# A bidirectional decay scan feeding a ternary feed-forward block: the scan stage rebuilt as a cascade with a residual division, and the down projections of the last two batches in two float32r parts

**Profiler page.** How to read it: one execution, slowest core, us unless ns; L and a number is a source line. 1 busy time by engine, 2 the same in 40 slices (tenths; PEclk the granted TensorE clock), 3 DMA queues, 4 the chain that set the end, 5 groups by cost and what they waited for, 6 DMA issues and landing times. The chain is left out here.

```text
span 86.9 us, 886 instructions
## 1 busy us (share of the span) xinstructions
PE 45.4 (52%) x272; PEld 40.6 (47%) x272; DVE 75.9 (87%) x96; ACT 42.7 (49%) x72; POOL 45.5 (52%) x44
## 2 busy tenths in 40 slices
PE   0000000000000999700049999991999999999940
PEld 0000000000000899600037778981787899999930
DVE  0078999999998999999999999999998799898760
ACT  5058859109203910397069609744924966453000
POOL 4009999999993502567039774730524044842300
PEclk9999999999999999997555599999579999999999
DMA  0889999200000000000000000030000001200033
GB/s 27 226 138 386 412 407 384 76 0 0 0 0 0 0 0 8 0 0 0 8 0 11 0 0 0 0 121 4 0 0 0 0 0 43 85 0 0 4 119 123
DMA packets 2455, 5.61 MB, mean 65 GB/s; under 512 B 400, under 2 KB 784, under 8 KB 2320
## 3 DMA queue, kind: packets, MB, share of 16 engines
q1 hardware_dynamic: 2304, 5.38, 18.0%
q10 hardware_dynamic: 144, 0.13, 0.4%
HBM read 4.47 MB, written 1.05 MB: 63 GB/s over the span
## 5 line engine op out<-in xcount | busy, mean ns | idle before, releaser
L538 PE MATMUL gu<-y_hi,wgu_hi 128*128 128x256 f32 x88 | 19.4, 305 | 5.6 <-ACT y_hi L284 5.6
L565 PE MATMUL dn<-hdn,wd 128*128 128x256 f32 (+1 forms) x48 | 15.7, 497 | 10.3 <-DVE hdn L443 10.3
L538 PE MATMUL gu<-y_lo,wgu_hi 128*128 128x256 f32 x88 | 18.8, 297 | 0.0
L565 PEld LDWEIGHTS dn<-hdn,wd 128*128 128x128 f32 (+1 forms) x48 | 11.9, 255 | 13.7 <-issue 11.3
L538 PEld LDWEIGHTS gu<-y_hi,wgu_hi 128*128 128x128 f32 x88 | 14.9, 207 | 6.4 <-ACT y_hi L284 5.7
L180 POOL TENSOR_SCALAR dk<-mask,decay 128x514 f32<-128x514 f32 x8 | 12.3, 1546 | 5.1 <-DVE decay L355 5.1
L538 PEld LDWEIGHTS gu<-y_lo,wgu_hi 128*128 128x128 f32 x88 | 14.7, 205 | 0.2 <-DVE y_lo L424 0.2
L289 ACT ACTIVATE sg<-gu,chan 128x256 f32<-128x256 f32 (+1 forms) x24 | 10.9, 474 | 5.2 <-PE gu L538 5.1
L526 PE MATMUL dn<-wsum,ones 128*1 128x2 f32 (+1 forms) x4 | 0.4, 165 | 22.3 <-ACT wjunk L296 22.3
L378 DVE TENSOR_TENSOR_SCAN bwd<-dk,ek 128x1028 f32<-128x1028 f32 x4 | 12.0, 2994 | 0.0
L214 POOL TENSOR_SCALAR h_hi<-hdn 128x256 fp32r<-128x256 f32 (+1 forms) x12 | 6.2, 522 | 9.0 <-DVE hdn L443 8.7
(11 more groups left out here) (56 smaller groups left out, 92.7 us busy)
## 6 DMA issues: line engine op xcount, KB each, us to landing
wgu<-wgu_in SPq DMA_DIRECT2D x1, 1408.0 KB, 9.6
k<-k_in SPq DMA_DIRECT2D x4, 256.0 KB, 8.3
x<-x_in SPq DMA_DIRECT2D x4, 256.0 KB, 8.5
wd<-wd_in SPq DMA_DIRECT2D x1, 768.0 KB, 11.1
out<-res SPq DMA_DIRECT2D x3, 256.0 KB, 2.4
out<-res SPq DMA_DIRECT2D x2, 128.0 KB, 1.9
cond<-cond_in ACTq DMA_DIRECT2D x1, 128.0 KB, 3.8
chan<-chan_in SPq DMA_DIRECT2D x1, 9.0 KB, 3.6
```

The costliest lines, as they stand in the source:

```text
L538: last = nc.tensor.matmul(gu[j][:, s], w_gu[:, c, 2 * j + s], part[:, b % 2, c], start=n == 0, stop=n == len(terms) - 1)
L565: last = nc.tensor.matmul(down_bank(b, c), w[:, c * P:(c + 1) * P], h, start=j == 0 and n == 0, stop=j == NF)
```

**Old kernel.**

| What | Value |
|---|---|
| time of three runs | 89.0, 88.69, 88.53 us |
| profiled execution, first to last instruction | 86.9 us on core 0 (its device time is not recorded apart) |
| busy: VectorE, TensorE, GpSimd, ScalarE | 75.9, 45.4, 45.5, 42.7 us |
| mean granted clock of TensorE | 0.921 |
| first matmul of gate_up(0) | 28.10 us |
| y of batch 0, 1, 2, 3 written | 27.4, 44.1, 59.9, 69.8 us |
| down(0), down(1) start | 44.62, 60.45 us |
| last result written | 84.4 us |

**Reference program.**

```python
def _bi_wkv(r, k, v, w, u, time_emb):          # r = x, k = v = fside
    tf = sigmoid(sum(time_emb, axis=-1))[:, None, None]
    decay = exp(-exp(w))[None, :] * (0.5 + 0.5 * tf[:, :, 0])
    ek = exp(minimum(k, 30.0)); ekv = ek * v
    # nf, df: forward scans a = a * decay + ekv, b = b * decay + ek
    # nb, db: the same scans from the last time step to the first
    euk = exp(minimum(u + k, 30.0))
    num = nf + nb - ekv + euk * v
    den = df + db - ek + euk
    return sigmoid(r) * (num / maximum(den, 1e-08)) * (0.8 + 0.2 * tf)

def _ffn(x):                                    # weights in {-1, 0, 1}; 704 hidden units
    g = (x @ gate_w.T) * gate_s
    u = (x @ up_w.T) * up_s
    return (silu(g) * u) @ down_w.T * down_s

out = x + _ffn(_bi_wkv(x, fside, fside, w, u, cond))
```

**Modification.**

- The backward scan takes the forward scan's output as its input. ScalarE multiplies that output by `1 - decay^2` first (`scale_forward`), and the backward scan then gives the joined sums in `ek` directly. The joining passes `sides` on VectorE go away.
- GpSimd keeps only the memsets and `weigh_values(3)`. The decay rows come from ScalarE (from VectorE for batch 0), the numerator's addition and all of the division run on VectorE, the leading parts of the hidden values on ScalarE, and those of the weights by a copy over DMA from SBUF to SBUF.
- Batch 0 keeps the Newton step and goes through `gate_up(0)` in plain float32. Batches 1 to 3 divide by `quotient_parts`: a leading quotient, the residual `numerator - den * y_hi`, and the residual times the reciprocal.
- The factor from `cond` moves out of the gate into `gu_scale`, and the gate is one pass, `(tanh + 1) * bonus`.
- The exactness sum of the weights is taken once, behind `reciprocals(1)` and the scaling for batch 2 on ScalarE, and TensorE waits for it before everything but `gate_up(0)`.
- TensorE runs `gate_up(b)`, then `down(b - 1)`, for every b. Batches 2 and 3 have their down projections in two parts, as before.
- Buffers `ek`, `dk`, `euk`, `th` become one for each batch, and the loads are in another order (`k` of batch 1 ahead of `x` of batch 0).

```diff
-POOL_NEWTON = (1, 2)
 SPLIT = (2, 3)
-LEAD_AFTER = (4, 4, 1, -1)
-DOWN_FIRST = (0, 1, 1, 0)
...
+            sp.dma_start(wgu_hi[:, :, :, :].bitcast(F32), wgu[:, :, :, :]).then_inc(wgu_hi_s, 16)
+            sp.wait_ge(wd_s, 16)
+            sp.dma_start(wd_hi[:, :, :].bitcast(F32), wd[:, :, :]).then_inc(wd_hi_s, 16)
...
+            pool.wait_ge(ylo_s, 1)
+            weigh_values(3)
...
+            def decays(b):
+                act.wait_ge(scal_v, 5)
+                act.wait_ge(zeros_s, 1)
+                nc.scalar.activation(
+                    dk[:, b, 1:2 * ROW + 1].rearrange("p (c s t) -> p c s t", c=HC, s=2)[:, :, :, 0:T],
+                    decay[:, :, b:b + 1].unsqueeze(3).broadcast_to([P, HC, 2, T]), ACT.Copy).then_inc(dk_s, 1)
+
+            def scale_forward(b, c):
+                n = 1 + sum(c >= c1 for _, c1 in scans(b))
+                act.wait_ge(fwd_s, scans_before(b) + n)
+                if b == 0 and c == 0:
+                    act.wait_ge(gain_s, 3)
+                nc.scalar.activation(fwd[:, b % 2, c, :, 0:T], fwd[:, b % 2, c, :, 0:T], ACT.Copy,
+                                     scale=gain[:, 2, c, b:b + 1]).then_inc(scaled_s, 1)
...
+            def h_lead(b, j):
+                rows = P if j < NF else TAIL
+                act.wait_ge(hdn_s, NJ * b + j + 1)
+                nc.scalar.activation(h_hi[0:rows, SPLIT.index(b), j], hdn[0:rows, b % 2, j], ACT.Copy).then_inc(hhi_s, 1)
...
             tanhs(0)
-            gate(0)
-            exps(1)
+            decays(1)
             tanhs(1)
-            gate(1)
-            weight_lows(wgu[:, 0], wgu_s, 0)
             act.preload_act_table_set("natural_log_exp_and_others")
             reciprocals(0)
-            weight_lows(wgu[:, 1], wgu_s, 1)
-            y_lead(0)
-            exps(2)
-            weight_lows(wd, wd_s, 2)
-            for b in range(1, B + 1):
-                if 1 < b < B - 1:
-                    exps(b + 1)
-                if b < B:
-                    reciprocals(b)
-                    act.preload_act_table_set("silu_and_others")
+            scale_forward(1, 0)
+            scale_forward(1, 1)
+            exp_k(2)
+            exp_uk(2)
+            decays(2)
+            exp_k(3)
+            exp_uk(3)
+            for b in range(1, B):
+                reciprocals(b)
+                if b + 1 < B:
+                    scale_forward(b + 1, 0)
+                    scale_forward(b + 1, 1)
+                if b == 1:
+                    for c in range(HC):
+                        weight_lows(wgu[:, c], wgu_s, c)
+                    weight_lows(wd, wd_s, HC)
+                act.preload_act_table_set("silu_and_others")
                 for j in range(NJ):
                     silu(b - 1, j)
-                    if j == LEAD_AFTER[b - 1]:
-                        y_lead(b)
+                    if b - 1 in SPLIT and j >= 1:
+                        h_lead(b - 1, j - 1)
+                if b - 1 in SPLIT:
+                    h_lead(b - 1, NF)
+                if b == 1:
+                    decays(3)
                 if b + 1 < B:
                     tanhs(b + 1)
-                    gate(b + 1)
                     act.preload_act_table_set("natural_log_exp_and_others")
-
+            for j in range(NJ):
+                silu(B - 1, j)
+                if j >= 1:
+                    h_lead(B - 1, j - 1)
+            h_lead(B - 1, NJ - 1)
...
             def backward(b):
...
+                for c0, c1 in scans(b):
+                    dve.wait_ge(scaled_s, HC * b + c1)
+                    nc.vector.tensor_tensor_scan(flat(ek, b, c0, c1)[:, ::-1],
+                                                 dk[:, b, 1 + c0 * ROW:1 + c1 * ROW][:, ::-1],
+                                                 flat(fwd, b % 2, c0, c1)[:, ::-1], 0.0, ALU.mult,
+                                                 ALU.add).then_inc(both_s, 1)
+
+            def bonuses(b):
+                dve.wait_ge(euk_s, HC * (b + 1))
+                nc.vector.scalar_tensor_tensor(bonus[:, b % 2], euk[:, b], EXP_CAP, k[:, b],
+                                               ALU.min, ALU.mult).then_inc(bonus_s, 1)
             def denominator(b):
                 p = b % 2
...
+                dve.wait_ge(both_s, scans_before(b + 1))
+                nc.vector.scalar_tensor_tensor(den[:, p], euk[:, b], EXP_CAP, ek[:, b, :, 0, 0:T],
                                                ALU.min, ALU.add).then_inc(dsum_s, 1)
                 dve.wait_ge(dsum_s, b + 1)
                 nc.vector.tensor_scalar(den[:, p], den[:, p], DEN_FLOOR, None, ALU.max).then_inc(den_s, 1)
...
+            def numerator(b):
+                dve.wait_ge(bonus_s, b + 1)
+                nc.vector.tensor_tensor(bonus[:, b % 2], bonus[:, b % 2], ek[:, b, :, 1, 0:T],
+                                        ALU.add).then_inc(num_s, 1)
             def gated(b):
                 p = b % 2
                 dve.wait_ge(num_s, b + 1)
-                dve.wait_ge(gate_s, b + 1)
-                nc.vector.tensor_tensor(bonus[:, p], bonus[:, p], gt[:, p], ALU.mult).then_inc(gated_s, 1)
-
...
+            def quotient_newton():
+                dve.wait_ge(rec_s, 1)
+                dve.wait_ge(gated_s, 1)
+                nc.vector.tensor_tensor(dr[:, :], den[:, 0], rec[:, 0], ALU.mult).then_inc(newton_s, 1)
+                nc.vector.tensor_tensor(q0[:, :], bonus[:, 0], rec[:, 0], ALU.mult).then_inc(newton_s, 1)
+                dve.wait_ge(newton_s, 2)
+                nc.vector.scalar_tensor_tensor(y0[:, :], dr[:, :], 2.0, q0[:, :], ALU.subtract, ALU.mult,
+                                               reverse0=True).then_inc(y0_s, 1)
+
+            def quotient_parts(b):
                 p = b % 2
                 dve.wait_ge(rec_s, b + 1)
-                nc.vector.tensor_tensor(dr[:, p], den[:, p], rec[:, p], ALU.mult).then_inc(dr_s, 1)
                 dve.wait_ge(gated_s, b + 1)
...
+                if b >= 3:
+                    dve.wait_ge(gu_s, NJ * (b - 1))
+                nc.vector.tensor_tensor(y_hi[:, p], bonus[:, p], rec[:, p], ALU.mult).then_inc(yhi_s, 1)
+                dve.wait_ge(yhi_s, b)
+                nc.vector.tensor_tensor(prod[:, p], den[:, p], y_hi[:, p].bitcast(F32), ALU.mult).then_inc(prod_s, 1)
+                dve.wait_ge(prod_s, b)
+                nc.vector.tensor_tensor(rest[:, p], bonus[:, p], prod[:, p], ALU.subtract).then_inc(rest_s, 1)
+                dve.wait_ge(rest_s, b)
+                nc.vector.tensor_tensor(y_lo[:, p], rest[:, p], rec[:, p], ALU.mult).then_inc(ylo_s, 1)
...
+            nc.vector.tensor_scalar(
+                dk[:, 0, 1:2 * ROW + 1].rearrange("p (c s t) -> p c s t", c=HC, s=2)[:, :, :, 0:T],
+                decay[:, :, 0:1].unsqueeze(3).broadcast_to([P, HC, 2, T]), 1.0, None, ALU.mult).then_inc(dk0_s, 1)
+            forward(0)
+            nc.vector.tensor_scalar(gain[:, 0], decay[:, :, :], -1.0, 1.0, ALU.mult, ALU.add).then_inc(gain_s, 1)
+            nc.vector.tensor_scalar(gain[:, 1], decay[:, :, :], 1.0, None, ALU.add).then_inc(gain_s, 1)
+            dve.wait_ge(gain_s, 2)
+            nc.vector.tensor_tensor(gain[:, 2], gain[:, 0], gain[:, 1], ALU.mult).then_inc(gain_s, 1)
+            clamp(1)
...
             bonuses(0)
-            clamp(1)
-            forward(0)
+            weigh_values(1)
             backward(0)
-            for b in range(B):
+            denominator(0)
+            numerator(0)
+            gated(0)
+            clamp(2)
+            quotient_newton()
+            forward(1)
+            clamp(3)
+            for b in range(1, B):
+                bonuses(b)
+                backward(b)
+                denominator(b)
+                numerator(b)
+                gated(b)
                 if b == 1:
-                    clamp(3)
-                sides(b, 0)
-                sides(b, 1)
-                if b >= 1:
-                    bonuses(b)
-                denominator(b)
+                    weigh_values(2)
                 if b + 1 < B:
                     forward(b + 1)
-                gated(b)
+                if b >= 2:
+                    result(b - 2)
+                quotient_parts(b)
+                for j in range(NJ):
+                    hidden(b - 1, j)
+                    if b - 1 in SPLIT and j == 4:
+                        hidden_rest(b - 1, 0)
+                if b - 1 in SPLIT:
+                    hidden_rest(b - 1, 1)
+                    tail_rest(b - 1)
                 if b == 1:
-                    weigh(1)
-                if 2 <= b < B - 1:
-                    result(b - 2)
-                if 1 <= b < B - 1:
-                    backward(b + 1)
-                if b not in POOL_NEWTON:
-                    newton(b)
-                if b == 0:
-                    weigh(0)
-                quotient(b)
-                if b == 0:
-                    clamp(2)
-                    y_rest(b)
-                    backward(1)
```

(175 more changed lines are left out.)

219 lines of the change are left out of this document (59 added, 160 removed).

**After the run.** The edit cost 17.3% of the run time.

The changed kernel takes 104.07 us (median of four runs, 103.52 to 104.7) against 88.66 us: 1.173 times the time of before, 95% interval 1.168 to 1.179, that is 15.4 us slower. The span of its profiled execution is 102.2 us, of a run of 104.03 us. Where one run of a kernel fell into a slower state, as one run of the kernel before with its order changed did, the time given is the median of its other runs. The down projections of the last two batches in two parts, which the title names, are the same in both kernels and are no part of the difference.

A forecast was written before the change was run, and what follows sets the result against it. TensorE was taken to set the pace after a flag near 43.5 us, in 16.7 us cycles: gate_up(3) and down(2) near 86, 9 us more, span near 95, plus 1.8 outside; predicted 96.0 us, range 90.5 to 100.5.

The forecast's parts named there:

- The direction: Whole kernel: a shorter VectorE list gains nothing, as TensorE sets the pace; 0.88 chance of slower by over 0.5%.
- The prices on VectorE: VectorE: joining passes (7.2 us) go, floor pass 1.29 to about 0.45, about eleven passes at 0.69 added; 68 us busy.
- The start: Up to the flag: y of batch 0 near 21 us instead of 27.4, TensorE waiting for the flag until about 43.5.
- from the flag to the first matmul: TensorE ahead of gate_up(1): its wait ends with the flag, about 43.5 us; no time given for load or branch.
- The cycle: Loop of result, division, hidden, gate_up and down across VectorE and TensorE: 0.9 + 2.8 + 0.5 + 6.5 + 6 = 16.7 us.
- The end: Behind result(2): six hidden passes, their rests, the tail, the last result and the store, 9 us more.
- The sum: Whole timeline: result(0) near 57 us, y of batch 3 near 76, gate_up(3) and down(2) near 86, span near 95.
- The step from span to time: Whole kernel: 1.8 us lie outside the span, taking a span near 95 us to a time of 96 us.
- The way to the other side: VectorE undisturbed, flag five us earlier, TensorE at full clock, waits nearly closed: 87 us; 0.08 chance of over 0.5% faster.

**Why the kernel became slower, and where the prediction was right and wrong.**

**The main cause.** The change rebuilt the scan stage and gave up three things of the schedule with it. The three together cost 24.2 us, and the rest of the change gains 8.8. The largest of the three is TensorE's order. `gate_up(b)` came ahead of `down(b - 1)`, and VectorE's list has `result(b - 2)` ahead of the division of batch b. So the divisions of batches 2 and 3 waited for a gate_up and a down projection in a row, and the next gate_up waited for that division: VectorE stood idle for 9.7 and 5.2 us there, and TensorE twice for 3.75 us. With the down projections of batches 0 and 1 put ahead again, and nothing else, the changed kernel took 92.67 us instead of 104.07. The same order put into the kernel before made it 3.9 us slower. The flag read late, behind the weight sums, is the second: with it early alone 96.16 us. `result(2)` ahead of the hidden passes of the last batch is the third: moved behind them alone, 96.85 us. With all three the kernel took 79.91 us, against 88.7 before.

**The direction: right.** The prediction said that a shorter VectorE list would not help because TensorE would set the pace from `gate_up(1)` on. VectorE's busy time fell from 75.9 to 64.0 us, and VectorE then waited 22.6 us ahead of results.

**The prices on VectorE: right, and a little better than said.** The joining passes (7.2 us) went. The denominator's floor pass fell from 1.29 to 0.43 us, as forecast for a pass that no longer meets GpSimd; GpSimd is busy for 1.6 us now instead of 45.5. In the kernel before all four floor passes ran beside an addition on GpSimd, and each ended 0.3 us behind that addition. Eleven 128x512 passes were added, as forecast, at 0.69 us each. The sum was put at 68 us and came to 64.0, since both scans (2.57 and 2.99 us each before), the gate (1.49) and the denominator's sum (1.19) ran at 2.3, 0.69 and 0.69 us as well. No run brought GpSimd's work back alone, so that GpSimd held these passes up is read from the rows and not tested. On this the Trainium skill, page "SBUF — State Buffer", section "Who interferes with whom", says that a VectorE instruction with two SBUF inputs contends with a GpSimd instruction that reads SBUF, and that in VectorE's two-port modes whoever issues second is fully blocked. The rows agree, as the two-input passes and the floor pass all fell to one steady duration each.

**The start: right to within 2 us.** y of batch 0 was forecast near 21 us and was written at 19.95. The flag was forecast near 43.5 and was there at 41.6.

**The step that failed first: from the flag to the first matmul.** The sum took the wait to end with the flag. In the trace 4.96 us pass between the flag and the first matmul of `gate_up(1)`, and nothing is waited for. With the value load, the branch and the float32 program behind it left out, and the wait for the flag kept, it was 0.2 us and the kernel took 99.96 us instead of 104.07. So the term that was taken as nothing is 4.1 us of time. The kernel before had a branch there too, hidden behind its wait for the hidden values: its second flag was ready at 40.2 us and the matmuls waited until 44.6 for those values. And its first load and branch fitted into the 1.6 us between its first flag and the first matmul. So its profile showed no price near 5 us, and the prediction named neither load nor branch.

**The cycle: its length right by luck, its parts wrong.** From one result over the division, the first hidden pass, gate_up and down to the next result it was put at 16.7 us, and the trace has 16.8 between `result(0)` and `result(1)`. But gate_up took 7.7 us in it, not the 6.5 of the sum, and the float32 down projection 5.0, not 6, and the two errors cancelled. The granted clock in the stretches of the three gate_up passes was 0.70, 0.67 and 0.66, part of each at 1.2 instead of 2.4 GHz, behind idle stretches of 9.5, 3.75 and 3.75 us; in the down projections behind them it was back at full, 1.00. The sum had spread the price of a lowered clock over both, 1.1 us on gate_up and 0.9 us on down, and all of it fell on gate_up.

**The end: the second missed term.** From `result(2)` to the end 9 us were forecast and 12.1 were measured (90.15 to 102.2). The hidden passes and their rests took 5.4 us, as they share ScalarE with the leading parts, and `down(3)`, which had waited 4.4 us, ran 4.2 us at a clock of 0.61, and the last result had to wait for it for 2.5 us. With `result(2)` moved behind the hidden passes, and nothing else, `down(3)` ran 2.6 us at full clock and the kernel took 96.85 us.

**The sum.** y of batch 3 was put near 76 us and came at 79.3: 5 us more from the branch, 1.9 less from the earlier flag. `result(2)` was put at 86 and began at 90.15, and the tail took 3.1 us more than its 9. That is the 7.2 us between the forecast span of 95 and 102.2, and the time of 104.07 us lies above the upper end of the range, 100.5. The step from span to time held with 1.8 us (104.03 against 102.2), but the forecast span of 95 us and 1.8 make 96.8 us, not the 96.0 that was given.

**The way to the other side** was VectorE's passes undisturbed, the flag five us earlier, a full clock and nearly closed waits, for 87 us. The first came true and did not help: VectorE's passes ran undisturbed and it waited 22.6 us for results. The flag came 1.9 us earlier, and the mean granted clock was 0.832. With the flag 7.3 us earlier and nothing else the kernel took 96.16 us at 0.889. The waits closed, at a clock of 0.951, only in the run that also put the down projections ahead again and moved `result(2)`, and it took 79.91 us. The order of the lists was the condition that this way did not name.

**What to carry to other kernels.**

When a change takes work off the busiest engine, trace the loop through the other engines before counting the gain: for each instruction that one engine waits for, ask what stands ahead of it in the other engine's list and whether that needs this wait. A consumer that is off the path (a result to be stored) belongs behind the work that feeds another engine: moving `result(2)` behind the hidden passes was worth 7.2 us. The work that such a consumer waits for belongs ahead, where the consumer stands in front of other work: `down(0)` and `down(1)` ahead of the gate_up passes were worth 11.4 us. Moving `result(0)` and `result(1)` behind the divisions instead was not tried. A rebuild of a stage and the order of the lists are separate changes, and should be timed apart: here the rebuild made the kernel 8.8 us faster and the order and placing 24.2 us slower.

**What the runs showed of the hardware.**

- A value load with a branch on TensorE over some 200 matmuls stood between the flag and the next matmul for 4.96 us in the change, 4.8 us with the order restored, 5.0 us with the flag early, 4.5 us with `result(2)` moved, 4.4 us with all three steps, and 0.2 us where load, branch and skipped program were left out. In each of the five with a branch one packet of the instruction queue, 0.02 MB, moved 2.0 to 2.3 us behind the flag, and in the one without none moved. The kernel before had a load and branch over `gate_up(0)` alone, with no such packet, and it fitted into 1.6 us. So most of the 5 us is no plain cost of the load. How it divides, and whether the distance to the target sets it, was not tried. On this the Trainium skill, page "Runtime: NRT & Kernel Launch", section "Instruction fetch mechanics", says that a taken branch out of the fetched window must wait until its target has been fetched. The traces agree in so far as a packet of instructions moved inside each of the five long waits, and none in the waits of 0.2 and 1.6 us.
- The order of work also costs clock. Two gate_up passes took 10.75 us back to back at full clock, and 7.68 and 7.80 us where each came behind 3.75 us of idle time, at granted clocks of 0.67 and 0.66.
